# Indirect transfers on GpSimd: one burst at the end of a step, or single transfers at four moments of it

### What does this kernel compute?

```python
x = x + window_attention(group_norm(x))      # 8x8 windows shifted by 4, 8 heads of 16, cosine scores, bias
t = x.reshape(32, 1024, 128)                 # 32 images, tokens, channels
t = t + banded_attention(layer_norm(t))      # windows of 128 tokens, 4 heads of 32, 32 tokens back
xf = layer_norm(t).reshape(-1, 128)
probs = softmax(xf @ gate_w + gate_b)        # 8 experts
w = top2(probs)                              # weight 0 for the other six
out = t + sum(w[:, e] * (gelu(xf @ W1[e] + b1[e]) @ W2[e] + b2[e]) for e in range(8))
```

### Which lines change?

The four moments of a step are: when the scores of a are there (a new wait for them), behind the two subtractions, behind the masked keys, and when the weighted values of b of the step before are there (a new wait). At each of them stands a quarter of the step's transfers. The order among transfers of one kind is kept; in steps with both kinds they now alternate. Their number, sources and destinations are the same.

```diff
+                def share(lo, hi, k):
+                    return range(lo + (hi - lo) * k // 4, lo + (hi - lo) * (k + 1) // 4)
+
                 def moves(k):

                     if t >= 5 and on(d):
                         scatter(d, 4 * (t - 5) + k)
                     if t == 0 and on(d - 1):
                         scatter(d - 1, 12 + k)
-                for w, tile in ((0, n), (1, nb)):
-                    if tiled(tile):
-                        below_max(w, tile)
+                    first = (0, 4, 8, 12, 16) if len(now) == 1 else (0, 6, 12, 16, 16)
+                    if now and 1 <= t <= 4:
+                        for row in share(first[t - 1], first[t], k):
+                            gather(now[0], row)
+                    first = (0, 6, 8, 10, 12)
+                    if len(now) > 1 and t >= 4:
+                        for row in share(first[t - 4], first[t - 3], k):
+                            gather(now[1], row)
+                    if len(before) > 1 and t == 0:
+                        for row in share(12, TOP * TILES, k):
+                            gather(before[1], row)
+
+                if tiled(n):
+                    pool.wait_ge(s_ready[0], n + 1)
+                moves(0)
+                if tiled(n):
+                    below_max(0, n)
+                if tiled(nb):
+                    below_max(1, nb)
+                moves(1)
                 for h in range(2):
                     if tiled(n + 1):
                         masked_keys(n + 1, h)
-                for k in range(4):
-                    moves(k)
-                if now:
-                    first = (0, 4, 8, 12, 16) if len(now) == 1 else (0, 6, 12, 16, 16)
-                    if 1 <= t <= 4:
-                        for k in range(first[t - 1], first[t]):
-                            gather(now[0], k)
-                if len(now) > 1 and t >= 4:
-                    first = (0, 6, 8, 10, 12)
-                    for k in range(first[t - 4], first[t - 3]):
-                        gather(now[1], k)
-                if len(before) > 1 and t == 0:
-                    for k in range(12, TOP * TILES):
-                        gather(before[1], k)
+                moves(2)
+                steps_done(pool, o_ready[1], nb)
+                moves(3)
```

### Where does the old version spend its time?

One profiled execution on the slowest core, in us unless ns is written; L12 is line 12 of the kernel. 1 busy time (PEld: TensorE's weight loads), 2 busy tenths in 40 slices (PEclk: granted clock), 3 DMA queues, 4 the chain that ended last, 5 costly groups with the idle time before them and its releaser, 6 DMA issues.

```text
span 3061.4 us, 76428 instructions
## 1 busy us (share of the span) xinstructions
PE 2512.5 (82%) x27210; PEld 1779.2 (58%) x27338; DVE 1959.8 (64%) x5091; ACT 1866.1 (61%) x3409; POOL 1805.4 (59%) x2054
## 2 busy tenths in 40 slices
PE   3788888888888899888888898888988888777760
PEld 1455565555666666666666666666666656555540
DVE  1468888888666666776676677676766776542222
ACT  1566666666677777666776777776777665442220
POOL 0334665555444444476666676666667888747466
PEclk9899999999999999899999999999999989878885
DMA  3243333335455444143343335333434344356663
GB/s 117 105 176 125 124 130 122 118 120 177 164 182 185 171 168 163 49 142 114 111 127 110 113 121 153 101 120 118 122 115 141 114 138 133 120 181 215 215 199 92
DMA packets 262423, 421.95 MB, mean 138 GB/s; under 512 B 41740, under 2 KB 141080, under 8 KB 261280
## 3 DMA queue, kind: packets, MB, share of 16 engines
q1 hardware_dynamic: 229280, 349.88, 34.2%
q0 software_dynamic: 32768, 67.17, 7.7%
HBM read 198.26 MB, written 231.22 MB: 140 GB/s over the span
## 4 chain that ended last, share of the span: by engine, by line
PE 25%; POOL 9%; ACT 9%; issue 7%; SPq 3%; DVE 2%; DMA 2%; ACTq 0%; POOLq 0%; DVEq 0%
PE bank_m L824 5%; POOL yg L1215 4%; POOL x_sorted L1205 3%; PE bank_m L817 3%; PE bank_to L751 2%; PE bank_s L706 2%; PE bank_s L791 2%; PE bank_s L719 1%; ACT L1162 1%; ACT pt_sb_a L1035 1%; PE bank_m L808 1%; ACT v_a L1020 1%; PE bank_to L760 1%; PE bank_s L797 1%; PE bank_s L729 1%
## 5 line engine op out<-in xcount | busy, mean ns | idle before, releaser
L1198 POOL TENSOR_TENSOR s_sb_a<-s_sb_a,mx_a 128x512 f32<-128x512 f32 x256 | 267.8, 1046 | 802.1 <-DVE mx_a L1548 800.8
L1205 POOL DMA_INDIRECT x_sorted<-xn_c,place_i x512 | 552.3, 1079 | 158.9 <-issue 140.4
L1215 POOL DMA_INDIRECT yg<-y_sorted,place_i x512 | 506.1, 988 | 191.1 <-issue 141.8
L1540 DVE TENSOR_TENSOR s_sb_a<-bank_s,bias_a 128x512 f32<-128x512 f32 x256 | 176.5, 689 | 348.1 <-PE bank_s L690 255.6
L817 PE MATMUL bank_m<-xe,wk_e 128*128 128x512 f32 x552 | 279.0, 631 | 34.1 <-ACT hid L1068 25.2
L824 PE MATMUL bank_m<-wk_e,hid 128*128 128x128 f32 x2208 | 284.4, 292 | 0.9 <-ACT hid L1068 0.9
L1198 POOL TENSOR_TENSOR s_sb_b<-s_sb_b,mx_b 128x512 f32<-128x512 f32 x256 | 270.9, 1058 | 17.7 <-DVE mx_b L1548 17.6
L824 PEld LDWEIGHTS bank_m<-wk_e,hid 128*128 128x128 f32 x2208 | 279.0, 209 | 2.0 <-issue 1.9
L1189 POOL TENSOR_TENSOR km_a<-qk_a,k_consts 128x128 f32<-128x128 f32 x512 | 226.4, 462 | 74.2 <-DVE qk_a L1392 74.2
L751 PE MATMUL bank_to<-k_consts,p_sb_b 128*128 128x128 f32 x1024 | 177.8, 299 | 91.0 <-ACT pt_sb_a L1035 73.6
L1040 ACT ACTIVATE p_sb_a<-s_sb_a 128x512 f32<-128x512 f32 x256 | 160.7, 628 | 145.4 <-POOL s_sb_a L1198 145.1
(11 more groups left out here) (218 smaller groups left out, 5867.5 us busy)
## 6 DMA issues: line engine op xcount, KB each, us to landing
y_sorted<-t_back SPq DMA_DIRECT2D x192, 512.0 KB
wk_e<-in_w_experts_dram SPq DMA_DIRECT2D x156, 321.0 KB
y_sorted<-yo SPq DMA_DIRECT2D x170, 256.0 KB
xs<-x_sorted SPq DMA_DIRECT2D x156, 256.0 KB
t_kept<-t SPq DMA_DIRECT2D x64, 256.0 KB, 2.1
t_back<-t_kept SPq DMA_DIRECT2D x32, 512.0 KB
xin<-in_x_dram SPq DMA_DIRECT2D x128, 112.0 KB
x_res<-in_x_dram SPq DMA_DIRECT2D x256, 56.0 KB
```

The source lines that it names most:

```text
L1198: pool.tensor_tensor(s[:, :, :], s[:, :, :], m[:, :, None].to_broadcast(shape), ALU.subtract).then_inc(s_sub[w], 1)
L1205: pool.indirect_dma_start(out=x_sorted[group_of[d] % XSIDES].ap(), out_offset=bass.IndirectOffsetOnAxis(ap=place_i[:, d, n:n + 1], axis=0) ...
L1215: pool.indirect_dma_start(out=yg[:, c % 2, n, :], out_offset=None, in_=y_sorted[side].ap(), in_offset=bass.IndirectOffsetOnAxis(ap=place_i ...
L1540: tt(s_sb[0][:, :, :].rearrange("p (r h) n -> p r (h n)", h=2), scores, bias_a[:, kind, :, :].rearrange("p (r h) n -> p r (h n)", h=2), AL ...
```

### What were the times without the change?

| | |
|---|---|
| median of 3 runs | 3065.05 us (3060.89 to 3070.32) |
| profiled execution, its own time | 3063.28 us |
| its span in the trace | 3061.4 us |
| mean granted TensorE clock | 0.922 |
| busy: PE | 2512.5 us (82%) |
| busy: DVE | 1959.8 us (64%) |
| busy: ACT | 1866.1 us (61%) |
| busy: POOL | 1805.4 us (59%) |
| chain that ended last, by engine | PE 25%, POOL 9%, ACT 9%, issue 7% |

### What was expected?

The attention chain, with GpSimd's two subtractions on it, was taken to bound a step. 3065 - 4 (ordinary passes) - 15 (two-sum passes) = 3046 us, with small new waits 3048 us; range 3028 to 3068.

### What happened to the run time?

Run time stayed within half a per cent, up by 0.40%.

The changed kernel takes 3072.53 us in the median of 34 runs (3061.36 to 3087.13); the kernel before, run beside it, 3060.36 us (34 runs, 3052.48 to 3074.90). The ratio is 1.0040, 95% interval 1.0029 to 1.0052: slower by about 12 us. The forecast was 3048 us and faster; the time lies outside its range of 3028 to 3068.

The account below looks back on a forecast made before the run.

Parts of the forecast that it names:

- should fit: Transfer ahead of GpSimd's subtraction: 1.3 us, against about 2.1 us of VectorE's additions and maximum after the scores.
- The tail behind the passes keeps its order: Work behind the passes: its order was to stay unchanged, with the same 1,024 transfers issued; no cost was counted.
- The gain in the two-sum passes: Three passes with two sums, each 10 us longer than an ordinary one: half of 30 us, 15 us, taken as gain.
- The way to the other side: Transfer ahead of the subtraction stretched or late: 0.15 us in some 200 steps, 3095 us with nothing gained; slower 0.10.

### Why was the prediction wrong?

**What it cost, by a two-by-two table.** The change did two things at once, and each was made and unmade on the chip. Ratios to the kernel before, with 95% intervals:

| | scatters and gathers alternate | scatters first, as before |
|---|---|---|
| a quarter ahead of the masked keys | 1.0040 (1.0029 to 1.0052), the change | 1.0010 (0.9993 to 1.0027) |
| that quarter behind the masked keys | 1.0018 (1.0005 to 1.0031) | 0.9980 (0.9964 to 0.9997) |

Down a column, the quarter ahead of the masked keys costs 0.22% and 0.30%; along a row, the alternating order costs 0.30% and 0.38%. That is 7 to 9 us and 9 to 12 us of 3060, and with both mended the kernel is faster than before by 6 us. The intervals of the two kernels in either row do not overlap; those down a column overlap by 0.0002 and 0.0004, so the size of the keys' share is less sure than that of the order's. So the measured outcome, 12 us slower, has two main causes, and these runs do not tell which is the larger: the next scores on TensorE wait for masked keys that a transfer holds up on GpSimd, and the scatters that release an expert group's loads are issued behind gathers. The sum of the forecast had no term for either. The alternation alone, with every transfer still in one burst behind the masked keys, took 3067.86 us against 3062.98 (ratio 1.0030, 1.0015 to 1.0046; the quotient of the medians is 1.0016).

**The transfer "should fit" ahead of the subtraction: right for one path, and the other was not looked at.** The forecast weighed GpSimd's work only against the subtraction: 3.1 us of idle time ahead of it, 1.3 us for a transfer. Nothing contradicts that part. With one quarter at the scores alone the kernel was not told apart from the one before (ratio 1.0010, 0.9991 to 1.0029), and with both faults mended, this quarter still in its place, the kernel was faster than before. But GpSimd also makes the masked keys of the next step, and TensorE's next scores need them. A transfer put between the second subtraction and the keys puts the keys off by 1.3 us. In short steps there is not that much room: the waits of the scores for the keys rose from 12.9 us to 60.5 us over the kernel.

**Not each of these waits costs its length.** Of the 60.5 us of waiting 29 stand in the three passes with two sums, and the others are of 0.4 to 1.4 us each; an ordinary pass with such a wait at t = 7 (0.83 us) took 83.65 us where one without it took 83.52. In the two-sum passes the moment has two transfers, and the keys behind them run into VectorE's work on the expert outputs: 2.24 us instead of 0.77, and 5.00 us of waiting in one step. In the traces of the two kernels with the quarter ahead of the keys, seven pairs of masked keys took over 1.9 us; in each trace with that quarter elsewhere, one or two. Cut into stretches (us; the first ones begin at the first subtraction of the pass named), single profiled executions took:

| | before | the change | scatters first | quarter behind the keys | both mended |
|---|---|---|---|---|---|
| up to pass 7 | 519.6 | 524.0 | 522.6 | 522.9 | 529.5 |
| passes 7 to 9 | 205.6 | 215.0 | 205.0 | 204.7 | 206.9 |
| passes 10 to 28 | 1593.9 | 1584.8 | 1588.7 | 1594.5 | 1592.0 |
| pass 29 to the last window subtraction | 263.7 | 267.8 | 268.0 | 260.5 | 259.5 |
| behind it | 478.5 | 484.9 | 475.0 | 481.2 | 478.1 |

In the fourth stretch, that of the two-sum passes, the quarter ahead of the keys goes with 7 to 8 us more, like the 7 to 9 us of the columns above. In the last stretch the alternating order goes with 3 to 10 us more; over all nine traces that stretch took 480 to 485 us with the alternating order and 475 to 478.5 us without it. But each is one execution, and the other stretches differ by up to 10 us in both directions for reasons that were not found, so this shows where the two losses can lie and does not add up their size.

The Trainium skill, "GPSIMD Engine Reference", Specifications, says that GpSimd's paths to SBUF are shared with VectorE, with contention where VectorE runs an instruction with two SBUF inputs. The trace agrees: L1537 and L1540, which add two SBUF tensors, run while the keys take 2.24 us.

**The granted clock was lower in some executions.** In passes 7 to 9 the profiled execution of the change took 215.0 us where the kernel before took 205.6, and TensorE's granted clock was 0.88 of full speed against 0.96, in stretches of 1.2 GHz among those of 2.4: from 603 to 609 us it stands at 0.50 of full speed, a little behind 3 us with the wait for the keys in which TensorE was busy for 1.50 us (597 to 600), and from 612 to 630 us at full speed. It falls likewise to 0.50 in the passes beside it (531 to 537 and 675 to 681 us), each time behind the wait for the keys. The windows view (PE, PEld, DVE, ACT, POOL busy, then the clock, the share of the transfer engines, GB/s), before:

```profile
519.64:725.23 205.59, 175.08 (x2205) 118.09 (x2216) 173.07 (x458) 129.88 (x265) 119.74 (x144) 0.96 0.36 132
```

after:

```profile
524.01:739.01 215.00, 190.69 (x2200) 129.62 (x2211) 166.31 (x457) 130.00 (x265) 119.33 (x144) 0.88 0.35 126
```

and the change with the scatters first, which has the same late keys:

```profile
522.58:727.57 204.99, 177.83 (x2200) 117.75 (x2211) 166.66 (x456) 129.91 (x265) 119.25 (x145) 0.95 0.36 132
```

In this last one the scores waited 1.30 us at the same place and the clock did not fall, so the waits alone do not bring it. In the change TensorE needed 190.7 us of busy time for the work that took it 175.1 before. Among the nine profiled executions such a fall stands only in kernels with a transfer ahead of the keys: in two of these three, 0.88 and 0.90 with 215.0 and 211.5 us, while the third is the one above with 0.95; the six others have 0.94 to 0.97 and 204.7 to 206.9 us. The runs of the change also spread more, 3061 to 3087 us against 3052 to 3075. The longer runs of the change are those with the lower mean clock, 0.915 to 0.920 in the ten longest and 0.922 to 0.928 in the ten shortest; which of the two brings the other was not tested. The Trainium skill, "TensorE: Matmul & The Clock Gate", HAM oscillation, describes waits of TensorE, there for loads, that come back each round of a loop, and a clock that falls in each. In the trace with 215.0 us the wait and the fall come back so too; the 205.0 us with the same waits show that it depends on more.

**"The tail behind the passes keeps its order": wrong.** The code of the tail is the same, but what releases it is not. In steps with both kinds of transfer the quarters make scatters and gathers alternate, and the last scatter of image 29 is issued behind three gathers, 3 x 1.28 = 3.8 us later. It releases the zero fill and the loads of the fifth expert group; TensorE's transposes then waited 4.31 + 2.24 us for them, none before, and the first scatter behind the last subtraction came 19.0 us behind it instead of 11.2. With scatters first again these were 0.79 us and 11.9 us. All six kernels with the alternating order have the wait (5.3 to 6.6 us), and of the three without it none has more than 0.8 us. The wait and the part behind the passes account for about 6 us; where the rest of the 9 to 12 us lies, if it is there, the traces do not show.

**The gain in the two-sum passes was mis-sized.** The forecast took the 10 us by which such a pass is longer than an ordinary one, 30 us in three, as GpSimd's burst and half of them as gain. With both faults mended the stretch of those passes shortened from 263.7 to 259.5 us, 4 us, and the kernel by 0.2% or 6 us, where the forecast had 15 us and 17. That GpSimd has no idle time at a step boundary showed only that the subtraction came late there, not how much sooner the step would have ended.

**The way to the other side** that was named, a stretched or late transfer ahead of the subtraction that costs 0.15 us in each step and gives 3095 us, is not what happened: with a quarter at the scores the time was not told apart from before. Nor was the wait for the weighted values shown to cost anything: with it and the last quarter alone the kernel took 3071.55 us (ratio 1.0038), but that kernel has the alternating order too, which alone gives 1.0030, and with both faults mended this wait is still there and the kernel is faster than before.

**What stays open.** The intervals reach about 0.15% to either side, so what a single moment costs or brings below 5 us is not told. The kernels were also not all measured beside the same runs of the kernel before, and the table takes each ratio to its own. The quarter ahead of the keys alone, with the other three in one burst, took 3073.03 us (ratio 1.0050), 0.2% over the order alone; in its profiled execution the two-sum passes took 253.9 us, less than in any other, and passes 7 to 9 took 211.5 us at a clock of 0.90. It has one transfer at that moment where the change has two, and only one pair of its masked keys took over 1.9 us. So the quarter ahead of the keys need not cost in the two-sum passes. How these come together in its median was not tried.

### What carries over to other kernels?

Before moving work of an engine that runs in order, list every product that the engine makes in the step and who needs it next, not only the one on the path in view: here a transfer of 1.3 us fitted ahead of one consumer and not ahead of the other. Cutting mixed work into equal shares also changes its order; look for the one transfer that a later stage is waiting for, and keep it first. An engine without idle time at a boundary gives a bound on what can be won, and the gain is read from what ends the step behind it.

### What did the runs show of the hardware that was not expected?

An indirect transfer mostly holds GpSimd for 0.94 to 1.0 us and about 0.3 us of issue, but single ones took up to 3.1 us: the one at 1531.29 us before the change took 3.09 us beside VectorE's multiplication of the expert outputs by their weights (1531.25, 2.28 us). Two multiplications of 128x128 went from 0.77 to 2.24 us beside VectorE's additions of the expert outputs, and to 3.87 us beside that multiplication. A wait of 1.3 us per pass stood beside passes of 71.7 us at a granted clock of 0.88 and of 68.3 us at 0.95, in two kernels whose instructions in those passes are the same.
